# Graph attention and product-key attention on one core: diagonals shared by two engines, graph steps between logits, a prologue in parts, and an output store in two pieces

### Which function is being tuned?

```python
x = x + graph_attention(layernorm(x), adj, W, a, gamma, beta)
# graph_attention: softmax over neighbours of leaky_relu(src_i + dst_j), weighted sum of h, layernorm
z = layernorm(x)
q = (z @ Wq) * 128 ** -0.5
for each row and head:                 # product keys
    s0, i0 = top16(z @ Wq_pk[0] @ keys0);  s1, i1 = top16(z @ Wq_pk[1] @ keys1)
    w, pos = top16(s0[:, None] + s1[None, :]);  w = softmax(w)
    ind = head * 16384 + i0 + 128 * i1     # 16 table rows
    k = sum_k w[k] * keys_table[ind[k]];   v = sum_k w[k] * values_table[ind[k]]
out = softmax(causal(q @ k.T)) @ v     # all rows of a head
x = x + out @ Wo
```

### What does the change do?

Diagonals of an early unit: ScalarE makes the first 8, now right after the exponentials of the slot instead of at its end, and VectorE makes the last 8. TensorE does up to two of the graph steps of slot v between the logits pieces of slot v + 1. All masks of a slot are made at its end. In the prologue the rows come in two loads (12 tiles and 14), each normalized by itself; the split into three parts is shared by VectorE and ScalarE; the masks of the first pass are kept for the second. At the end all tiles but the last two are stored before the last two units are added.

```diff
+    def kept_steps(v):
+
+        if v < 0 or v + 1 >= UA:
+            return range(0)
+        r = steps_of(v)
+        return r[len(r) - min(len(r), chunks[unit(v + 1).t] - 1):]
+
+    def own_steps(v):
+        r = steps_of(v)
+        return r[:len(r) - len(kept_steps(v))]
...
+    def mask_no(q):
+        return q if q < PAIRS else q - PAIRS
+
     def masks_done(v):
-        return (steps_done(v) + 1) // 2
+        return mask_no((steps_done(v) + 1) // 2)
...
-        scaled = big[:, 0:T // 2 * GH * HX].rearrange("p (t h n) -> p t h n", t=T // 2, h=GH)
+        SC = T // 2 * GH * HX
+        scaled = [big[:, o_pk + k * SC:o_pk + (k + 1) * SC].rearrange("p (t h n) -> p t h n", t=T // 2, h=GH) for k in range(2)]
+        assert 2 * SC <= 2 * NH * (P + NK) and PAIRS * 2 * W2 <= o_h
+        first_masks = big[:, 0:PAIRS * 2 * W2].bitcast(BF16).rearrange("p (b k m n) -> p b k m n", b=PAIRS, k=2, m=2)
+
+        def mask_pair(n, k):
+
+            return first_masks[:, n, k, :, :] if n < PAIRS else masks[:, n % RM, k, :, :]
...
+        parts = [(g + k, part) for g in (0, 2) for part in range(2) for k in range(2)]
...
+        order = ([("x", c) for c in range(T1 // 4)] + [("h", c) for c in range(T1 // HT)]
+                 + [("x", c) for c in range(T1 // 4, CH)] + [("h", c) for c in range(T1 // HT, HF)])
...
-            sp.dma_start(xres[:], x).then_inc(x_in, 16)
+            for k, (t0, t1) in enumerate(((0, T1), (T1, T))):
+                sp.dma_start(xres[:, t0:t1, :], x[:, t0:t1, :]).then_inc(x_in[k], 16)
...
+            out_tiles = out.rearrange("(t p) c -> p t c", p=P)
+            sp.wait_ge(y_added, NU - 2)
+            sp.dma_start(out_tiles[:, 0:T - 2, :], xres[:, 0:T - 2, :]).then_inc(out_done, 16)
             sp.wait_ge(y_added, NU)
-            sp.dma_start(out.rearrange("(t p) c -> p t c", p=P), xres[:]).then_inc(out_done, 16)
+            sp.dma_start(out_tiles[:, T - 2:T, :], xres[:, T - 2:T, :]).then_inc(out_last, 16)
             sp.wait_ge(out_done, 16)
+            sp.wait_ge(out_last, 16)
...
             def sum_rows(n):
-                if n.late:
-                    pe.wait_ge(diag_late, n.u - UA + 1)
-                else:
-                    pe.wait_ge(diag_ready, n.u + 1)
+                pe.wait_ge(diag_dve, n.u + 1)
+                if not n.late:
+                    pe.wait_ge(diag_act, n.u + 1)
...
-                steps = steps_of(v) if graph else ()
+
+                kept, steps = (kept_steps(v - 1), own_steps(v)) if graph else ((), ())
...
                     if c == min(1, chunks[n.t] - 1):
                         scores(ahead)
+                    if c < len(kept):
+                        graph_step(kept[c])
...
-                    if q >= RM:
-                        act.wait_ge(step_done, 2 * (q - RM) + 2)
-                    nc.scalar.activation(masks[:, q % RM, 0, :, :], adj_pair[:, q % RA, :, :], ACT.Sign)
-                    nc.scalar.activation(masks[:, q % RM, 1, :, :], adj_pair[:, q % RA, :, :], ACT.Sign,
+                    if q >= PAIRS + RM:
+                        act.wait_ge(step_done, 2 * (q + PAIRS - RM) + 2)
+                    nc.scalar.activation(mask_pair(q, 0), adj_pair[:, q % RA, :, :], ACT.Sign)
+                    nc.scalar.activation(mask_pair(q, 1), adj_pair[:, q % RA, :, :], ACT.Sign,
                                          scale=-1.0).then_inc(mask_ready, 1)
...
-                for k in range(TOPK):
+                for k in range(TOPK // 2):
                     ins = nc.scalar.activation(diag[:, n.d, k, :], ident[:], ACT.Copy, scale=wts[:, n.ring, k:k + 1])
-                ins.then_inc(diag_ready, 1)
+                ins.then_inc(diag_act, 1)
...
-                if early_masks is not None:
-                    mask_pairs(*early_masks)
+                if diag_for is not None and not diag_for.late:
+                    diagonals(diag_for)
+                for b, k in roots:
+                    block_root(b, k)
...
-                if diag_for is not None and not diag_for.late:
-                    diagonals(diag_for)
...
-                mask_pairs(0, 2 * PAIRS)
+                for i, (g, part) in enumerate(parts):
+                    half, k = divmod(g, 2)
+                    act.wait_ge(scaled_ready, i + 1)
+                    nc.scalar.copy(split_sb[:, half * (T // 2):(half + 1) * (T // 2), :, k, part, :], scaled[g % 2]).then_inc(part_ready, 1)
+                    if i % 2:
+                        mask_pairs(2 * (i // 2), 2 * (i // 2) + 2)
+                mask_pairs(8, PAIRS)
...
-            norm(xn, xres[:], sq, 1).then_inc(xn_ready, 1)
...
+            less_mean(0, 0, T1)
+            variance(0, T1)
+            less_mean(1, T1, T)
+            scaled_rows(0, 0, T1)
+            variance(T1, T)
+            scaled_rows(1, T1, T)
...
-            def split(k):
+            def split_all():
 
                 n = T // 2
-                for t0 in (0, n):
+
+                def begin(g):
+                    half, k = divmod(g, 2)
+                    t0, buf = half * n, scaled[g % 2]
                     fac = v_fac[:, k, t0:t0 + n, :]
-                    out_h = scaled[:, :, :, 0:HD]
-                    mark(nc.vector.tensor_tensor(out_h, h_ext[:, t0:t0 + n, 0:P].rearrange("p t (h n) -> p t h n", h=GH),
+                    if g >= 2:
+                        after(done[g - 2])
+                    mark(nc.vector.tensor_tensor(buf[:, :, :, 0:HD], h_ext[:, t0:t0 + n, 0:P].rearrange("p t (h n) -> p t h n", h=GH),
                                                  fac.unsqueeze(3).to_broadcast([P, n, GH, HD]), ALU.mult))
-                    after(mark(nc.vector.tensor_copy(scaled[:, :, :, HD:HX].rearrange("p t h o -> p t (h o)"), fac)))
-                    for part in range(3):
-                        to = split_sb[:, t0:t0 + n, :, k, part, :]
-                        after(mark(nc.vector.tensor_copy(to, scaled)))
-                        if part < 2:
-                            after(mark(nc.vector.tensor_tensor(scaled, scaled, to, ALU.subtract)))
+                    after(mark(nc.vector.tensor_copy(buf[:, :, :, HD:HX].rearrange("p t h o -> p t (h o)"), fac)))
+                    dve.sem_inc(scaled_ready, 1)
+
+                def rest_of(g, part):
+                    half, k = divmod(g, 2)
+                    t0, buf = half * n, scaled[g % 2]
+                    dve.wait_ge(part_ready, parts.index((g, part - 1)) + 1)
+                    cut = split_sb[:, t0:t0 + n, :, k, part - 1, :]
+                    if part == 1:
+                        after(mark(nc.vector.tensor_tensor(buf, buf, cut, ALU.subtract)))
+                        dve.sem_inc(scaled_ready, 1)
+                    else:
+                        done[g] = mark(nc.vector.tensor_tensor(split_sb[:, t0:t0 + n, :, k, 2, :], buf, cut, ALU.subtract))
+
+                done = {}
+                for g in (0, 2):
+                    begin(g)
+                    begin(g + 1)
+                    rest_of(g, 1)
+                    rest_of(g + 1, 1)
+                    rest_of(g, 2)
+                    rest_of(g + 1, 2)
+                after(own[0])
...
                 after(mark(nc.vector.reciprocal(wrec[:, b:b + 1], wsum[:, b:b + 1])))
+                after(mark(nc.vector.tensor_scalar(wts[:, b, :], wexp[:, b, :], wrec[:, b:b + 1], None, ALU.mult)))
+                k0 = 0
                 if not n.late:
-                    nc.vector.tensor_scalar(wts[:, b, :], wexp[:, b, :], wrec[:, b:b + 1], None, ALU.mult).then_inc(wts_ready, 1)
-                    return
-                after(mark(nc.vector.tensor_scalar(wts[:, b, :], wexp[:, b, :], wrec[:, b:b + 1], None, ALU.mult)))
+                    dve.sem_inc(wts_ready, 1)
+                    k0 = TOPK // 2
                 if not (isinstance(n.u, int) and n.u < 2):
                     dve.wait_ge(kv_ps, n.u - 1)
-                nc.vector.tensor_tensor(diag[:, n.d, :, :], ident_ps.unsqueeze(1).to_broadcast([P, TOPK, P]),
-                                        wts[:, b, :].unsqueeze(2).to_broadcast([P, TOPK, P]), ALU.mult).then_inc(diag_late, 1)
+                nc.vector.tensor_tensor(diag[:, n.d, k0:TOPK, :], ident_ps.unsqueeze(1).to_broadcast([P, TOPK - k0, P]),
+                                        wts[:, b, k0:TOPK].unsqueeze(2).to_broadcast([P, TOPK - k0, P]), ALU.mult).then_inc(diag_dve, 1)
```

More of the change, by code:

```diff
@@ L332, in value_tile @@
             return v_late[:, (t - TA) * P:(t - TA + 1) * P]
-        x_in = sem("x_in")
+        x_in = [sem("x_in0"), sem("x_in1")]
         w_in = sem("w_in")
@@ L358, in build @@
         wide_ready = sem("wide_ready")
+        scaled_ready = sem("scaled_ready")
+        part_ready = sem("part_ready")
         split_ready = sem("split_ready")
@@ L392, in build @@
         wts_ready = sem("wts_ready")
-        diag_ready = sem("diag_ready")
-        diag_late = sem("diag_late")
+        diag_act = sem("diag_act")
+        diag_dve = sem("diag_dve")
```

(89 more changed lines are left out.)

### Where does the old version spend its time?

The page is one execution under the profiler, slowest core; times in us unless marked ns, Lnnn a source line. Parts: engine busy times, 40 slices in busy tenths (PEclk is TensorE's granted clock), DMA queues, the critical chain, the costliest instruction groups (busy, mean ns, idle before and its releaser), DMA issues.

```text
span 4541.9 us, 73946 instructions
## 1 busy us (share of the span) xinstructions
PE 3919.0 (86%) x22455; PEld 3157.5 (70%) x22455; DVE 3517.7 (77%) x12690; ACT 2319.1 (51%) x6477; POOL 3165.1 (70%) x3340
## 2 busy tenths in 40 slices
PE   3477678788888888888899999999999999999998
PEld 3266566666676667677677777777777777777776
DVE  7788878887887888788787777877777777787772
ACT  3366666666666677676533334334343343434333
POOL 0376677777766676676777777777777777777773
PEclk8788888998988899999999999999999999999999
DMA  2355455555555555455443333333333333333332
GB/s 73 89 159 152 146 156 161 168 160 159 166 152 165 152 171 172 150 184 158 147 121 105 120 106 105 120 106 119 106 105 119 105 120 106 106 120 106 106 106 70
DMA packets 281694, 592.29 MB, mean 130 GB/s; under 512 B 60480, under 2 KB 165056, under 8 KB 280000
## 3 DMA queue, kind: packets, MB, share of 16 engines
q0 software_dynamic: 159744, 436.42, 32.5%
q1 hardware_dynamic: 121536, 150.96, 10.6%
HBM read 572.85 MB, written 14.29 MB: 129 GB/s over the span
## 4 chain that ended last, share of the span: by engine, by line
PE 54%; POOL 13%; ACT 12%; DVE 12%; issue 8%; DMA 1%; DVEq 0%; POOLq 0%; ACTq 0%
PE ps L709 24%; POOL big L561 13%; PE ps L746 10%; PE ps L731 8%; ACT big L911 7%; PE ps L637 4%; PE ps L736 3%; DVE big L1135 2%; PE ps L639 2%; DMA big<-adj_cols 1%; PE ps L723 1%; ACT big L973 1%; ACT big L949 1%; PE ps L696 1%; ACT big L898 1%
## 5 line engine op out<-in xcount | busy, mean ns | idle before, releaser
L561 POOL DMA_INDIRECT big<-kv_table,row_no x3328 | 3159.8, 949 | 1283.6 <-issue 1019.3
L709 PE MATMUL ps<-big 128*128 128x256 f32 x6656 | 1606.9, 403 | 275.0 <-ACT big L911 189.6
L709 PEld LDWEIGHTS ps<-big 128*128 128x128 f32 x6656 | 1345.4, 204 | 527.9 <-ACT big L911 219.5
L1377 DVE TENSOR_SCALAR_CACHE_REDUCE big<-ps 128x512 f32<-128x512 f32 x576 | 398.3, 692 | 559.6 <-PE ps L731 553.6
L731 PE MATMUL ps<-big 128*128 128x512 f32 (+3 forms) x1568 | 729.9, 576 | 116.8 <-DVE big L1377 109.7
L962 ACT ACTIVATE big<-big,nmax 128x512 f32<-128x512 f32 (+3 forms) x784 | 520.5, 665 | 605.2 <-DVE nmax L1393 604.9
L746 PE MATMUL ps<-big 128*128 128x128 f32 x5616 | 754.0, 278 | 39.7 <-ACT big L973 36.1
L746 PEld LDWEIGHTS ps<-big 128*128 128x128 f32 x5616 | 683.8, 192 | 70.8 <-ACT big L973 65.0
L973 ACT COPY big<-ps 128x512 f32<-128x512 f32 (+3 forms) x784 | 413.9, 543 | 485.2 <-PE ps L736 483.9
L1135 DVE SCALAR_TENSOR_TENSOR big<-ps,neg_d,big 128x256 bf16<-128x256 f32 x1352 | 543.2, 475 | 81.6 <-ACT big L898 78.9
L731 PEld LDWEIGHTS ps<-big 128*128 128x128 f32 x1568 | 242.9, 193 | 381.1 <-DVE big L1377 372.0
(11 more groups left out here) (150 smaller groups left out, 4178.1 us busy)
## 6 DMA issues: line engine op xcount, KB each, us to landing
big<-adj_cols SPq DMA_DIRECT2D x338, 256.0 KB
big<-kv_table,row_no POOLq DMA_INDIRECT x3328
kv_spill<-big SPq DMA_DIRECT2D x48, 256.0 KB, 4.6
big<-kv_spill SPq DMA_DIRECT2D x8, 1536.0 KB, 7.1
big<-kv_spill SPq DMA_DIRECT2D x8, 1280.0 KB, 6.9
big<-kv_spill SPq DMA_DIRECT2D x8, 1024.0 KB, 5.7
big<-kv_spill SPq DMA_DIRECT2D x8, 768.0 KB, 4.9
big<-kv_spill SPq DMA_DIRECT2D x8, 512.0 KB, 4.3
```

What stands on the lines that cost most here:

```text
L561: nc.gpsimd.indirect_dma_start(rows_of(n)[:, k, :], None, kv_table[:, :], bass.IndirectOffsetOnAxis(ap=row_no[:, n.ring, k:k + 1], axis=0) ...
L709: mm = pe.matmul(ps[:, B_KV, 0:256], diag[:, n.d, k, :], rows[:, k, :], start=(k == 0), stop=(k == TOPK - 1))
L1377: nc.vector.tensor_scalar(prob[:, c * 512:c * 512 + w], ps[:, bank, 0:w], SCALE, None, ALU.mult, ALU.max, accum_out=smax[:, c:c + 1]).then ...
```

### What were the times without the change?

| stretch, us | stage | TensorE busy | VectorE busy | ScalarE busy | GpSimd busy | granted clock |
|---|---|---|---|---|---|---|
| 0 to 50 | prologue | 21.62 | 26.23 | 9.79 | 5.27 | 1.00 |
| 50 to 100 | split, first gates | 10.21 | 46.24 | 16.48 | 0.00 | 0.59 |
| 100 to 180 | first passes, first choices | 35.25 | 66.19 | 41.72 | 11.56 | 0.78 |
| 420 to 800 | early slots | 289.32 | 305.78 | 239.12 | 264.21 | 0.87 |
| 1200 to 1600 | early slots | 334.34 | 315.07 | 259.95 | 274.36 | 0.90 |
| 2300 to 3400 | late slots | 1066.44 | 851.18 | 436.19 | 832.30 | 1.00 |

### What was expected?

GpSimd, TensorE and VectorE were taken as near their limit in the early slots, with GpSimd's gathers as floor. From 4544 us, 80 (early slots), 20 (prologue) and 4 (end) were subtracted: 4440 us, range 4385 to 4495.

### What happened to the run time?

Change in run time: -1.1%.

The median fell from 4542.72 us to 4491.25 us (4489.71 to 4493.55, four runs each side), a ratio of 0.9888 with a 95% interval of 0.9871 to 0.9905. That is a gain of 51 us where 104 were forecast. The profiled execution of the changed kernel had a span of 4491.7 us, against 4541.9.

The account below looks back on a forecast made before the run.

Parts of the forecast that it names:

- 80 us were booked for the early slots: 96 early slots, 202 to about 2275 us: earlier, halved diagonals were to save 80 us, about 0.8 us per slot.
- The step that failed: Early slots: VectorE, waiting 135.1 us for logits, could absorb about 110 us of product, with not much left over.
- The price of the product itself: Early slots: half of a 2292 ns product adds 1.15 us of VectorE work per slot, about 110 us in all.
- The cap: Early slots: GpSimd's gather floor, 20.1 us per slot, was to cap the stage's gain near its 134 us wait.
- The diagonals' wait on TensorE: Early slots: most of TensorE's 189.6 us idle for ScalarE's diagonals was to go, with diagonals made earlier and in halves.
- The prologue: Before the early slots: sharing copies and starting on 12 tiles saves about 15 us, keeping first masks 5: 20 us.
- The early store: End of the kernel: a small last store instead of the whole output was to save about 4 us.
- The graph steps between logits: Early slots: graph steps between logits pieces were only to help keep TensorE supplied with work; no separate size given.
- The rival that was named: Early slots: VectorE already sets them, keeps all waits and adds 110 us, giving about 4630 us; chance of slower 0.04.

### Why the prediction missed half of the gain

The direction was right, and the time lay within the range, near its slow end. The gain was a little under half of the forecast (51 of 104 us), and the missing half is one term: 80 us were booked for the early slots, and 19.1 came.

**The cause.** The change moved half of the early diagonals to VectorE, where one product of the identity and the weights makes 8 of them. In the early slots of the changed kernel a large part of this work stands in the time. With VectorE's product left out alone, and nothing moved to another engine (the sums used ScalarE's 8 diagonals twice), the kernel took 4446.08 instead of 4491.25 us: 45 us less, for 104.2 us less work on VectorE. With all 16 diagonals on VectorE it took 4573.75 us, 82.5 more for 101.5 us more work, and was slower than the kernel before. Of the 45 us, 37.1 lie in the last 60 of the early slots. There VectorE sets the pace: TensorE waits 166.2 us for it to read the logits. In the first 35 slots the gathers of GpSimd do: TensorE waits 97.1 us for gathered rows there.

**The step that failed.** The prediction said that VectorE's 135.1 us of waiting for logits could absorb the product, since much of that wait was TensorE being late, and it still booked 80 us of gain. Filling that wait with 110 us of work leaves 25 us; the rest of the 80 had no source. The two waits that the sum joined also lie in different places. Of VectorE's 135.1 us, 129.7 were in the last 60 slots. TensorE waited for ScalarE's diagonals for only 56.3 us there, and for 114.2 us in the first 35. So the last 60 slots, with 66.5 us more work on VectorE, gained 4.2 us (1315.54 to 1311.36). In the first 35 slots the wait for diagonals gave way to the one for gathered rows, and they gained 14.9 us (739.53 to 724.59).

That 25 us lie near the measured 19.1 is partly luck. Over the whole stage VectorE's waits for logits fell by 77.1 us, and its waits for ScalarE's masks, which the prediction did not count, by 70.8 us.

The price of the product itself, 1.15 us per slot, was nearly right; the trace has 1225 ns for the half product (128 x 1024). The Trainium skill, page "VectorE: DVE Perf Modes", section "The TRN2 errata — SBUF-src ops pay a fixed extra latency per instruction", gives (N + 151) / 0.96 ns for an fp32 `tensor_tensor` addition of N elements, and found it exact at 512 and 2048. Taken for this multiplication of 1024 elements, that is an estimated 1224 ns, and the trace agrees.

**The cap.** GpSimd's gathers were taken as what caps the gain, at 134 us for the whole stage. They are a floor: 1451.46 us busy and 478.9 us that the profile puts down to issue for 1530 gathers in the changed kernel, 20.2 us for 16. With 12 of 16 gathers in the early units the kernel took 4474.54 us, only 17 less, and 14.4 of them came in the first 35 slots. With the product gone as well, leaving out the same gathers gave 40 us (4446.08 to 4405.99). Removing both gives 85 us; removing one alone gives 45 or 17. In the first 35 slots each hides the other: there the product alone gives 7.5 us, the gathers alone 14.4, and both together 44.2 (724.59 to 680.43 us). Even without the product, the early slots gain 63.7 us over the kernel before (2055.07 to 1991.39 us), and not 80.

**Which engine to ask.** Before the change VectorE and TensorE had almost the same busy time between the marks, 1665.41 and 1658.90 us. That was there to be read: relief for TensorE was paid with work for an engine that was as full. The Trainium skill, page "Perfetto Trace Analysis", section "Identifying the Most-Contended Engine", says that the engine of the highest occupancy is the one to improve first. For the last 60 slots of the changed kernel the trace agrees: VectorE is the busiest there (1121.51 of 1311.36 us), and leaving out its product gave 37.1 us. For the first 35 it does not: VectorE is the busiest there too (649.89 of 724.59 us), but leaving out its product gave 7.5 us, and a quarter of the gathers 14.4. GpSimd's busy time leaves out the issue of its gathers; with it, GpSimd is at work for 98% of that part.

**What was right.** The diagonals' wait on TensorE (189.6 us) did vanish, and waiting turned up elsewhere: TensorE now waits 173.8 us for VectorE to read the logits, where it waited 109.4 before. The prologue gained 22.5 us to the first slot's mark (20 forecast): 14.6 by the first gates, which start at 75.45 instead of 90.05 us, and the rest in the two passes with kept masks and what follows them, which no run separates. The early store took 5.5 us off the end (4 forecast), since the last store is 128 KB and lands in 1.8 us. The graph steps between logits made no difference that can be told: without them the kernel took 4486.6 us, and the intervals overlap.

**The rival that was named.** A slower kernel was to come about if VectorE kept all its waits and got the product on top. It got the product, but its waits for logits fell from 202.3 to 125.2 us and those for masks from 72.7 to 1.9, and that kept the change on the fast side.

**What stays open.** With the product on ScalarE at the new place instead (16 diagonals there), the kernel took 4480.19 us; TensorE then waited 165.6 us for the key copies behind them. The last 60 early slots were 32.6 us shorter than in the changed kernel, and the first 35 were 24.3 us longer. Keeping the halves in the first 35 slots and giving ScalarE all 16 in the last 60 would by these figures take about 4459 us, an estimate; it was not tried. With the product left out, TensorE's granted clock between the marks was 0.92 instead of 0.91, and no run shows what part of the 45 us that is.

### What carries over to other kernels?

Before moving work to an engine, write down its own ledger for the stage: busy, waits, and what ends each wait. Do it for each part of the stage in which another wait ends last, since a wait in one part cannot absorb work in another. If the engine's busy time equals that of the engine being relieved, expect a good part of the moved work to come off the gain, and count its idle time only once. Where two limits lie within a few per cent of each other, test them together as well as alone, since either alone hides the other.

### What was not expected of the hardware?

Leaving out a quarter of the early gathers moved the time by only 17 us with VectorE's product in place, and by 40 us without it, although GpSimd is at work on gathers or their issue for 95% of the stage. It is 98% in the first 35 slots, where fewer gathers gave 14.4 us, and 93% in the last 60, where they gave 2.8: with 7% of idle time the engine was not the limit there.
